# A graph network on one core: tails in seven sets, part rows for the second gathered chunk, the input norm between one-hot groups

## The chip, the cores and the metric

The kernel runs on one core of a Trainium2 chip. The metric is the device time in microseconds of one execution. The engines are named as the profile names them: PE (matrix products; PEld is its weight load), DVE (vector), ACT (scalar), POOL (which also issues the indirect gathers) and SP (which issues all other transfers).

## The reference

There are 3125 nodes of 128 numbers and 103,125 edges, sorted by destination, self loops among them.

```python
h = maximum(layernorm(x), 0)
for W_l, W_r, b in layers_max:                    # two "max" layers
    aggr = segment_max(h[src], dst)
    o = aggr @ W_l + b + h @ W_r
    h = relu(o / maximum(norm(o), 1e-12))
x = x + h
h = maximum(layernorm(x), 0)
for w, sw, b in layers_sum:                       # two "sum" layers, 8 relations
    xt = einsum('nd,rde->rne', h, w)
    h = relu(segment_sum(xt[rel, src], dst) + h @ sw + b)
return x + h
```

## The kernel before

Nodes are cut into 25 tiles of 128 source rows and 125 windows of 25 destination nodes. The program is written out by hand: each engine runs its own list of instructions in order, and semaphores alone tie the lists together. Its stages, in order of time:

- **Prepare** (0 to about 181 us, `pre_dve`). DVE works out, for each edge, its place among the edges of its window, and fields of bf16 numbers per edge (`lane`, `tile`, `b`, `cell`, and so on). A sum over checks (`bad`) gives a flag; with a flag of 0 the fast program runs (`fast_*`), otherwise a general one.
- **Fields and input norm.** PE turns ten fields (L1919), ACT copies each out of PSUM (L1808). DVE then does the layer norm of the input in whole passes of 128x3200 (L2191 to L2198), and `split` cuts `h` into three bf16 parts that sum to it (`h_parts`). PE turns `h` (`turn_h`) into `hT`.
- **One-hot groups** (`make_hots`, ten of them, 0 to 4 for the max layers, 5 to 9 for the sum layers). DVE makes `hots`, PE multiplies them (L1944, 200 products for each group), ACT copies the results to `max_st` or `sum_st`. So lists of lanes per window and tile come about, which go to DRAM (`V_d`, `lane_d`, `key_d`) and come back as lists. Edges that find no place in them are "leftovers": they stand in a list of up to 176 per window (max) or 192 (sum), and are gathered one list position at a time, for all windows at once.
- **Max layer** (twice). 50 slabs: SP loads `V_d` row k broadcast to all partitions into a ring of 4 (L1647), ACT (two steps, L1859 and L1863) or, for each third slab, DVE (L2297) makes a one-hot of it, PE multiplies it with `h_parts` in two halves (L1974), DVE takes the running maximum into `acc` (L2328). Beside it POOL gathers leftover rows (L1773), 16 to a group and 4 groups to the ring, and DVE scans them (L2311, two between halves). SP stores each scanned group of 16 to `rows_d` (L1638).
- **Tail of a max layer.** When all groups are stored, POOL gathers the last row of each node's run (`ends`, 25 gathers, L1780); PE turns them, DVE merges them into `acc` (L2342), PE computes `acc @ W_l + hT @ W_r` (L1987, L1988), and DVE adds the bias, squares, sums, scales, and (second layer) adds `x` and does the layer norm, each in whole passes of 3200 columns; then `split` and `turn_h`.
- **Sum layer** (twice). For each of 125 windows: 6 chunks are gathered by products (L2010, 24 instructions), ACT copies them out (L1890), DVE makes 8 masks `M` and copies the last window's sums (L2405), PE adds 6 chunks by 18 products (L2024) and the leftovers by 6 (L2034): two chunks of 128 rows with three parts each, fetched by two POOL gathers (L1790, L1793). Every 16 windows `close` applies the relation weights (L2047).

Between the one-hot groups and the first slab, SP, DVE and PE turn the sum layers' lists (L1625 to L1632, L1952 to L1957, L2283 to L2287), and only then (`prep_done`) do POOL and SP begin with the max layer.

Of the kernel before, what the change touches and what calls it, by code (L numbers as in the profile page):

```python
# [1298 lines left out]
LIST = 192  # L1299
LPH, LPL = 12, 16  # L1300
# [13 lines left out]
FIELDS = ("lane", "tile", "b", "cell", "mhi", "mlo", "c", "key", "shi", "slo")  # L1314
LROWS = 16
LGROUPS = LCAP // LROWS
LRING = 4
# [25 lines left out]
def leftover_slab(g):  # L1343
    return (41 * g) // 10 + 3


def made_by_vector(k):
    return k % 3 == 2
# [6 lines left out]
def build(nc, x, src, dst, edge_type_8, W_l1, W_r1, sb1, W_l2, W_r2, sb2, w1, sl1, rb1, w2, sl2, rb2, out):  # L1355
    inputs = (x, src, dst, edge_type_8, W_l1, W_r1, sb1, W_l2, W_r2, sb2, w1, sl1, rb1, w2, sl2, rb2, out)
    with ExitStack() as ctx:
# [68 lines left out]
        st = sb(ctx, "st", [P, 4, NT])  # L1426


        with ExitStack() as scope:
            fw = {f: sb(scope, f"w_{f}", [P, RAW], BF16) for f in FIELDS}  # L1430
# [42 lines left out]
            bad = sb(scope, "bad", [P, 8])  # L1473


        with ExitStack() as scope:
# [3 lines left out]
            max_st = sb(scope, "max_st", [P, NW * (NB + 2 * LPL)], BF16)  # L1480
            sum_st = sb(scope, "sum_st", [P, NW * 2 * CAP], BF16)
            lists = sb(scope, "lists", [P, 3, LIST], BF16)
            lists_s = sb(scope, "lists_s", [P, 3, LIST], BF16)
            keys_w = sb(scope, "keys_w", [P, FT * CAP], BF16)
            lst_a = sb(scope, "lst_a", [P, LIST])
            lst_b = sb(scope, "lst_b", [P, LIST])
# [6 lines left out]
        prep = hots[1][:, :, :].rearrange("p c n -> p (c n)").bitcast(F32)  # L1493
        x0, cen0, sq0, rest0 = [prep[:, i * NPAD:(i + 1) * NPAD].rearrange("p (i d) -> p i d", d=D) for i in range(4)]
        h0 = sum_st[:, :].bitcast(F32)[:, 0:NPAD].rearrange("p (i d) -> p i d", d=D)
# [45 lines left out]
        prep_done = sem("prep_done")  # L1541
# [9 lines left out]
        rows_stored = [sem(f"rows_stored{s}") for s in range(LRING)]  # L1551
        end_in = sem("end_in")
        ends_full, merged = sem("ends_full"), sem("merged")
        o_full, o_done = sem("o_full"), sem("o_done")
        x2_in = sem("x2_in")
        v2_in = [sem(f"v2_in{s}") for s in range(2)]
# [10 lines left out]
        def flagged(eng):  # L1567
            eng.wait_ge(flag_ready, 1)
            return eng.value_load(flag_i[:, :], min_val=0, max_val=1 << 20)

# [17 lines left out]
        def fast_sp(sp):  # L1588
            x_tiles = x[0:FT * P, :].rearrange("(i l) d -> l i d", l=P)
            rest_n = NODES - FT * P  # L1590
            sp.dma_start(x0[:, 0:13, :], x_tiles[:, 0:13, :]).then_inc(x_in, 16)
            sp.dma_start(x0[:, 13:FT, :], x_tiles[:, 13:FT, :]).then_inc(x_in, 16)
            sp.wait_ge(x_pad, 1)
            sp.dma_start(x0[0:rest_n, FT, :], x[FT * P:NODES, :]).then_inc(x_in, 16)
# [9 lines left out]
            for l in range(2):  # L1604
                sp.dma_start(rows_d[l][NW * LCAP:NW * LCAP + 1, :], zero_rows[0:1, 0:2 * D].bitcast(F32)).then_inc(zero_out, 16)
# [885 lines left out]
```

## Time and profile before

| | us |
|---|---|
| Median of 3 runs | 2159.81 (2158.07 to 2160.25) |
| Profiled execution, own time | 2161.88 |
| its span in the profile | 2159.9 |
| PE busy | 1600.7 (74%) |
| DVE busy | 1459.8 (68%) |
| ACT busy | 1059.1 (49%) |
| POOL busy | 931.0 (43%) |

The busy shares are averages over stages with different limits; the granted clock of PE is 1.00 where it has 2.4 GHz and 0.5 where it has 1.2 GHz. A row of the timeline names its start, its duration, the engine, the line of the kernel before, the operation, output and inputs, the number of merged instructions, and in brackets the idle time before it with what ended it.

### The profile page before, as it was taken

The numbers are of one execution on the slowest core, as the hardware profiler recorded it, in microseconds if no ns is written. First come the engines' busy times: TensorE is split into PE (matmuls) and PEld (weight loads), VectorE is DVE, ScalarE is ACT, GpSimd is POOL, SyncE is SP. The second block draws the span as 40 slices with busy tenths as digits, with TensorE's granted clock in tenths as the row PEclk, the third lists the DMA queues.
The fourth block names the chain that finished last, engine by engine and source line by source line (L and its number), as shares of the span: only waits on it lengthen the run. The fifth ranks groups of instructions, "written<-read, shape, count | busy, mean of one in ns | idle before, by whom it ended". The sixth has DMA issues, their size and how long they took to land.

```text
span 2159.9 us, 43885 instructions
## 1 busy us (share of the span) xinstructions
PE 1600.7 (74%) x17157; PEld 1158.4 (54%) x17157; DVE 1459.8 (68%) x4115; ACT 1059.1 (49%) x1767; POOL 931.0 (43%) x956
## 2 busy tenths in 40 slices
PE   0001488647888736888823699999998699999998
PEld 0001488643444334444413577777776577777776
DVE  2996999916999737989927555555554555555554
ACT  0002100008787407767601566666666466666664
POOL 4000000007777135777440555555553555555553
PEclk9998555558999967999966799999999799999999
DMA  1001000027787307777510633333331533333332
GB/s 48 0 0 52 24 2 13 1 43 271 259 261 260 125 25 243 246 249 256 183 50 0 205 106 115 109 103 115 114 91 34 194 100 114 115 99 113 115 90 64
DMA packets 104487, 248.76 MB, mean 115 GB/s; under 512 B 34146, under 2 KB 64704, under 8 KB 101522
## 3 DMA queue, kind: packets, MB, share of 16 engines
q1 hardware_dynamic: 66816, 169.38, 21.9%
q0 software_dynamic: 37456, 76.49, 13.6%
q8 instruction: 137, 2.24, 0.4%
q14 instruction: 78, 0.64, 0.1%
HBM read 212.08 MB, written 33.72 MB: 114 GB/s over the span
## 4 chain that ended last, share of the span: by engine, by line
PE 45%; DVE 24%; issue 19%; POOL 6%; DMA 4%; ACT 1%; SPq 1%; DVEq 0%; POOLq 0%; ACTq 0%
PE ps L2024 19%; PE ps L2010 13%; DVE acc L2328 11%; PE ps L2034 6%; PE ps L2047 4%; POOL ring L1773 3%; DVE ring L2311 2%; POOL ends L1780 2%; DVE run_f L2093 1%; PE ps L1974 1%; DVE hot_ring L2297 1%; DMA rows<-ring 1%; DMA ring<-table,list_idx 1%; DVE add_f L2091 1%; POOL raw L1747 1%
## 5 line engine op out<-in xcount | busy, mean ns | idle before, releaser
L1890 ACT CAST R<-ps 128x384 bf16<-128x384 f32 x1500 | 598.1, 507 | 262.7 <-PE ps L2010 262.7
L1974 PE MATMUL ps<-hot_ring,h_parts 128*128 128x391 bf16 x2400 | 441.2, 335 | 94.0 <-DVE acc L2328 58.0
L2024 PE MATMUL ps<-M,R 128*128 128x200 bf16 x4500 | 431.1, 250 | 1.0 <-issue 1.0
L2024 PEld LDWEIGHTS ps<-M,R 128*128 128x128 bf16 x4500 | 374.2, 98 | 82.0 <-issue 78.5
L1773 POOL DMA_INDIRECT ring<-table,list_idx x352 | 353.4, 1004 | 149.9 <-issue 105.0
L1790 POOL DMA_INDIRECT RL<-table,lidx_t x250 | 237.0, 948 | 363.5 <-PE ps L2034 308.4
L1974 PEld LDWEIGHTS ps<-hot_ring,h_parts 128*128 128x128 bf16 x2400 | 223.9, 99 | 311.3 <-issue 121.4
L2405 DVE COPY S<-ps 128x200 f32<-128x200 f32 x250 | 91.8, 367 | 391.1 <-PE ps L2034 391.1
L2328 DVE TENSOR_TENSOR acc<-acc,ps 128x1564 f32<-128x1564 f32 x196 | 347.9, 1777 | 6.7 <-PE ps L1974 6.5
L2010 PE MATMUL ps<-h_parts,hot 128*32 128x384 bf16 x6000 | 293.2, 331 | 44.3 <-issue 22.9
L1793 POOL DMA_INDIRECT RL<-table,lidx_t x250 | 266.6, 1067 | 77.3 <-issue 77.3
L2388 DVE TENSOR_SCALAR M<-key_no,key_t 128x200 bf16<-128x200 bf16 x1500 | 293.3, 286 | 0.0
L1863 ACT ACTIVATE hot_ring<-dist,one_c 128x3128 bf16<-128x3128 bf16 x67 | 194.4, 2902 | 86.7 <-PE ps L1974 85.5
L1944 PE MATMUL ps<-hots 128*128 128x41 bf16 (+1 forms) x2000 | 175.1, 268 | 62.7 <-DVE hots L2246 62.7
L1859 ACT ACTIVATE dist<-v_ring,minus_lane 128x3128 bf16<-128x3128 bf16 x67 | 194.4, 2902 | 52.2 <-DMA v_ring<-V_d 46.7
L2010 PEld LDWEIGHTS ps<-h_parts,hot 128*32 128x32 bf16 x6000 | 139.3, 97 | 142.2 <-issue 85.2
L1944 PEld LDWEIGHTS ps<-hots 128*128 128x128 bf16 x2000 | 173.2, 150 | 64.6 <-DVE hots L2246 37.1
L2034 PE MATMUL ps<-M,RL 128*128 128x200 bf16 x1500 | 169.6, 249 | 0.0
L2311 DVE SCALAR_TENSOR_TENSOR ring<-ring,list_same 125x128 f32<-125x128 f32 x352 | 123.3, 350 | 14.5 <-DMA ring<-table,list_idx 8.2
L2034 PEld LDWEIGHTS ps<-M,RL 128*128 128x128 bf16 x1500 | 131.8, 98 | 0.0
L1912 PE MATMUL ps<-bad,ones 128*1 128x1 f32 x2 | 0.2, 164 | 168.2 <-DVE bad L2177 168.2
L1758 POOL MEMSET x<- 128x128 f32 x1 | 0.2, 204 | 281.1 <-DVEq L2288 281.1
(256 smaller groups left out, 1177.7 us busy)
## 6 DMA issues: line engine op xcount, KB each, us to landing
v_ring<-V_d SPq DMA_DIRECT2D x100, 781.2 KB, 6.7
v<-lane_d SPq DMA_DIRECT2D x62, 768.0 KB
rows<-ring SPq DMA_DIRECT2D x22, 1000.0 KB
RL<-table,lidx_t POOLq DMA_INDIRECT x500
ring<-table,list_idx POOLq DMA_INDIRECT x352
table<-h_parts SPq DMA_DIRECT2D x2, 2304.0 KB
table<-sum_st SPq DMA_DIRECT2D x1, 1536.0 KB
table<-h_m SPq DMA_DIRECT2D x1, 1536.0 KB
```

The costliest lines, as they stand in the source:

```text
L1773: pool.indirect_dma_start(out=ring[:, s, k, :], out_offset=None, in_=table[l], in_offset=bass.IndirectOffsetOnAxis(ap=list_idx[:, at:at + ...
L1790: pool.indirect_dma_start(out=RL[:, s, 0, :], out_offset=None, in_=table[2 + m], in_offset=bass.IndirectOffsetOnAxis(ap=lidx_t[:, 0, w:w + ...
L1793: pool.indirect_dma_start(out=RL[:, s, 1, :], out_offset=None, in_=table[2 + m], in_offset=bass.IndirectOffsetOnAxis(ap=lidx_t[:, 1, w:w + ...
L1859: act.activation(dist[:, :], v_ring[:, kk % VRING, :], ACT.Square, bias=minus_lane1[:, :]).then_inc(dist_ready, 1)
L1890: act.copy(R[:, n % RRING, :], ps[:, n % GRING, 0:3 * D]).then_inc(r_ready, 1)
L1944: mm = pe.matmul(ps[:, 4 * (sg % 2) + i, v * width:(v + 1) * width], buf[:, 0:P, c], buf[:, HI_ROWS:HI_ROWS + width, c], start=(j == 0), s ...
L1974: mm = pe.matmul(ps[:, 4 * half + n, 0:BANK_N], h_parts[:, i, part, :], hot_ring[:, kk % HRING, c:c + BANK_N], start=(part == 0), stop=(pa ...
L2010: mm = pe.matmul(ps[t * CAP:(t + 1) * CAP, n % GRING, 0:3 * D], hot2[:, ss % 3, c:c + CAP], h_parts[:, 4 * q + t, :, :].rearrange("p c d - ...
L2024: mm = pe.matmul(ps[:, 6, 0:NKEYS], R[:, n % RRING, part * D:(part + 1) * D], M[:, ww % MRING, q, :], start=(q == 0 and part == 0), stop=F ...
L2034: mm = pe.matmul(ps[:, 6, 0:NKEYS], RL[:, s, c, part * D:(part + 1) * D], M[:, ww % MRING, CHUNKS + c, :], start=False, stop=(c == 1 and p ...
L2328: dve.tensor_tensor(part, part, full, ALU.max).then_inc(acc_done, 1)
L2388: dve.tensor_scalar(M[:, ww % MRING, q, :], key_no[:, :], key_t[:, q, w:w + 1], None, ALU.is_equal)
```

## The change

Five things are changed.

1. **Input norm between one-hot groups.** The fields are turned in another order, and the first group starts with each field as it is copied. The norm's passes stand behind groups 1, 2, 3, 5, 7 and 9 (`input_norm`). `x` is loaded into the memory of `hT`, which is turned only in the first tail.
2. **Start of the first max layer.** The loads of `V_d` and the one-hots of slabs 0 and 1 (now both by DVE) wait only for `pads_clear` 1, which POOL gives when group 8 has been multiplied. The sum lists' stores and loads stand in SP's queue behind four and eight of the slabs' loads, and their turning behind the first tail. POOL's gathers wait for the last group's products (before: for `prep_done`).
3. **Row stores in pieces.** Leftover rows are stored 4 at a time (44 stores a layer, before 11), and each of the 25 gathers of `ends` waits only for the pieces that its node can need. A check in the preparation (three passes of 1024 columns and two small operations) makes sure that the bound holds.
4. **Tails in seven sets.** Bias and `hT @ W_r` are put into PSUM before the merge is complete (`self_product`), and what follows runs by sets of four tiles with ACT taking the squares.
5. **Part rows.** The sum list holds at most 170 entries; the 42 behind the first 128 are gathered as three rows of 128 numbers each, one row for each part, so that the second chunk takes 1 product instead of 3.

```diff
 def made_by_vector(k):
-    return k % 3 == 2
+    return k % 3 == 2 or k < 2
...
+            def input_norm(sg):
+                if sg == 1:
+                    dve.wait_ge(x_in, 48)
+                    step(dve.tensor_reduce(st[:, 0, :], h0, AX.X, ALU.add))
+                    step(dve.tensor_scalar(st[:, 0, :], st[:, 0, :], -1.0 / D, None, ALU.mult))
+                if sg == 2:
+                    step(dve.tensor_tensor(h0, h0, over(st[:, 0, :]), ALU.add))
+                if sg == 3:
+                    step(dve.tensor_tensor(sq0, h0, h0, ALU.mult))
+                    dve.tensor_reduce(st[:, 1, :], sq0, AX.X, ALU.add).then_inc(sq_ready, 1)
+                if sg == 5:
+                    dve.wait_ge(root_ready, 1)
+                    step(dve.reciprocal(st[:, 3, :], st[:, 2, :]))
+                    dve.scalar_tensor_tensor(out=h0, in0=h0, scalar=0.0, in1=over(st[:, 3, :]),
+                                             op0=ALU.max, op1=ALU.mult).then_inc(h_ready, 1)
...
+            pool.wait_ge(scat_full, SLOT_CHUNKS - PARTS)
+            pool.memset(v_ring[:, :, NODES:NC], 0.0).then_inc(pads_clear, 1)
...
                 for b in range(NB):
+                    need = pieces_for_end(b)
+                    for piece in range(pieces_for_end(b - 1) if b else 0, need):
+                        s, n = ring_use(l, piece // GROUP_PIECES)
+                        pool.wait_ge(rows_stored[s][piece % GROUP_PIECES], 16 * (n + 1))
...
+                self_product(*QUADS[0])
+                turn_ends(*QUADS[0])
+                for q in range(1, 5):
+                    turn_ends(*QUADS[q])
+                    self_product(*QUADS[q])
+                self_product(*QUADS[5])
+                turn_ends(*QUADS[5])
+                turn_ends(*QUADS[6])
+                pe.wait_ge(merged, 7 * (l + 1))
+                for q in range(6):
+                    merged_product(*QUADS[q])
+                self_product(*QUADS[6])
+                merged_product(*QUADS[6])
...
+                if l == 0:
+                    stages = (norm_sum, next_h, rest, third_part)
+                else:
+                    dve.wait_ge(table_out[1], 112)
+                    stages = (norm_sum, centred, variance, layer_normed, rest, third_part)
+                for at in range(7 + len(stages) - 1):
+                    for lag in range(len(stages)):
+                        if 0 <= at - lag < 7:
+                            stages[lag](*QUADS[at - lag])
...
-                    for c in range(2):
-                        for part in range(3):
-                            mm = pe.matmul(ps[:, 6, 0:NKEYS], RL[:, s, c, part * D:(part + 1) * D],
-                                           M[:, ww % MRING, CHUNKS + c, :], start=False, stop=(c == 1 and part == 2))
+                    for part in range(3):
+                        pe.matmul(ps[:, 6, 0:NKEYS], RL[:, s, 0, part * D:(part + 1) * D],
+                                  M[:, ww % MRING, CHUNKS, :], start=False, stop=False)
+                    pe.matmul(ps[:, 6, 0:NKEYS], RL[:, s, 1, 0:D], M[:, ww % MRING, CHUNKS + 1, :],
+                              start=False, stop=True).then_inc(s_full, 1)
```

PE, from the last one-hot group to the first tail, before. `keys_w`, `lists_s` and `lst_b` are the sum lists:

```order
L1944 MATMUL ps<-hots 128x48 x1000
L1952 MATMUL ps<-ident_b,keys_w 128x128 x6
L1953 MATMUL ps<-ident_b,lists_s 128x128
L1954 MATMUL ps<-ident_b,lists_s 64x128
L1956 MATMUL ps<-ident,lst_b 128x128
L1957 MATMUL ps<-ident,lst_b 64x128
L1974 MATMUL ps<-hot_ring,h_parts 128x391 x1200
L1981 MATMUL ps<-ident,ends 128x125 x25
L1987 MATMUL ps<-w_l,acc 128x128
L1988 MATMUL ps<-w_r,hT 128x128
```

And in the changed program; `hT` holds the untransposed input here:

```order
L2017 MATMUL ps<-hots 128x48 x1000
L2063 MATMUL ps<-hot_ring,h_parts 128x391 x1200
L2029 MATMUL ps<-ident,hT 128x128 x25
L2069 MATMUL ps<-b_max,ones 128x512
L2072 MATMUL ps<-w_r,hT 128x128 x4
L2086 MATMUL ps<-ident,ends 128x125 x8
L2069 MATMUL ps<-b_max,ones 128x512
L2072 MATMUL ps<-w_r,hT 128x128 x4
L2086 MATMUL ps<-ident,ends 128x125 x4
```

The lists no longer stand between the last group and the slabs, and products with `w_r` stand ahead of and between the turned `ends`.

SP in the changed program, from the input's table to the first stores of scanned rows (before, the stores and loads of the sum lists and of `x` stood ahead of all loads of `v_ring`):

```order
L1631 DMA table<-hT 53x128
L1684 DMA v_ring<-V_d 128x3125 x4
L1647 DMA lane_d<-sum_st 24x125x32
L1648 DMA key_d<-sum_st 24x125x32
L1651 DMA left_s_d<-sum_st 12x125x16 x3
L1684 DMA v_ring<-V_d 128x3125 x4
L1655 DMA lists_s<-left_s_d 125x3x192
L1656 DMA keys_w<-key_d 125x768
L1660 DMA x<-in_x 128x24x128
L1661 DMA x<-in_x 53x128
L1684 DMA v_ring<-V_d 128x3125 x3
L1668 DMA rows<-ring 125x512
```

Four slabs' loads stand ahead of the lists' stores, four more ahead of their loads.

DVE in the middle of the first tail, before (whole passes):

```order
L2348 TENSOR_TENSOR o_t<-ps,b_max 128x128
L2351 TENSOR_TENSOR rest_m<-o_t 128x3200
L2352 TENSOR_REDUCE st<-rest_m 128x25
L2354 TENSOR_SCALAR st<-st 128x25
L2355 RECIPROCAL st<-st 128x25
L2357 SCALAR_TENSOR_TENSOR h_m<-o_t,st 128x3200
L2203 TENSOR_TENSOR rest_m<-h_m,h_parts 128x3200
```

and one full step of the changed program:

```order
L2493 TENSOR_REDUCE st<-rest_m 128x4
L2497 TENSOR_SCALAR st<-st 128x4
L2498 RECIPROCAL st<-st 128x4
L2499 SCALAR_TENSOR_TENSOR h_m<-ps,st 128x512
L2525 TENSOR_TENSOR rest_m<-h_m,h_parts 128x512
L2530 TENSOR_TENSOR h_parts<-rest_m,h_parts 128x4x128
```

Each step works on four sets at once, each set one stage further than the next.

## Rows read from the trace of the kernel before

**Rows 1.** Busy time in stretches: length, engine us (count), PE clock, DMA share, GB/s

```profile
220.00:300.00 80.00, 46.79 (x577) 46.47 (x578) 76.59 (x429) 8.73 (x26) 0.00 (x0) 0.51 0.01 2
...
1400.00:1600.00 200.00, 200.00 (x2736) 152.51 (x2735) 114.01 (x516) 135.11 (x338) 112.25 (x112) 1.00 0.36 112
```

**Rows 2.** Timeline, a pass of 1024 columns (start, us, engine, line)

```profile
98.71 1.22 DVE L2162 TENSOR_REDUCE bad<-nth 128x1 f32<-128x1024 int32 x1
```

**Rows 3.** Timeline, fields, input norm, first one-hot group

```profile
187.29 1.02 ACT L1808 COPY t_lane<-ps 128x1000 bf16<-128x1000 bf16 x1 [0.56 <-PE ps L1919]
...
195.21 3.49 DVE L2191 TENSOR_REDUCE st<-hots 128x25 f32<-128x3200 f32 x1 [13.85 <-DMA hots<-in_x]
...
226.64 1.54 DVE L2224 TENSOR_SCALAR hots<-t_mhi 128x200 bf16<-128x200 bf16 x12
```

**Rows 4.** Timeline, last one-hot group to the first slab

```profile
438.33 18.69 PE L1944 MATMUL ps<-hots 128*128 128x48 bf16 x200 [1.21 <-DVE hots L2246]
...
480.25 0.95 POOL L1773 DMA_INDIRECT ring<-table,list_idx  x1 [0.41 <-issue]
...
497.91 17.28 PE L1974 MATMUL ps<-hot_ring,h_parts 128*128 128x391 bf16 x88 [20.80 <-ACT hot_ring L1863]
```

**Rows 5.** Page, transfers of slab rows: KB each, median us to landing

```profile
v_ring<-V_d SPq DMA_DIRECT2D x100, 781.2 KB, 6.7
```

**Rows 6.** Timeline, scans, gathers and a one-hot in the max layers

```profile
516.76 0.73 DVE L2311 SCALAR_TENSOR_TENSOR ring<-ring,list_same 125x128 f32<-125x128 f32 x2
...
822.82 0.94 POOL L1773 DMA_INDIRECT ring<-table,list_idx  x1 [42.76 <-DMA table<-h_m]
...
828.16 7.05 PE L1974 MATMUL ps<-hot_ring,h_parts 128*128 128x391 bf16 x26 [8.39 <-DVE hot_ring L2297]
...
850.08 0.74 DVE L2311 SCALAR_TENSOR_TENSOR ring<-ring,list_same 125x128 f32<-125x128 f32 x2 [2.46 <-DMA ring<-table,list_idx]
...
868.24 1.03 DVE L2297 TENSOR_SCALAR hot_ring<-v_ring,lane 128x3128 bf16<-128x3128 bf16 x1
868.35 1.74 POOL L1773 DMA_INDIRECT ring<-table,list_idx  x1 [0.30 <-issue]
```

**Rows 7.** Line L1773, and waits (us in total, times, longest)

```profile
L1773 POOL DMA_INDIRECT ring<-table,list_idx x352: 940/944/3959, 480.3 to 1053.2; - x176
...
DVE ring L2311 <- DMA ring<-table,list_idx: 8.2, 4, 4.8
```

**Rows 8.** Timeline, tail of the first max layer

```profile
745.16 1.78 DVE L2328 TENSOR_TENSOR acc<-acc,ps 128x1564 f32<-128x1564 f32 x1 [0.23 <-PE ps L1974]
...
781.69 4.76 PE L1981 MATMUL ps<-ident,ends 125*128 125x125 f32 x25 [36.57 <-DMA ends<-rows,end_idx]
...
810.57 3.49 DVE L2357 SCALAR_TENSOR_TENSOR h_m<-o_t,st 128x3200 f32<-128x3200 f32 x1
```

**Rows 9.** Timeline, tail of the second max layer

```profile
1086.95 1.78 DVE L2328 TENSOR_TENSOR acc<-acc,ps 128x1564 f32<-128x1564 f32 x1 [0.23 <-PE ps L1974]
...
1206.45 4.03 PE L2010 MATMUL ps<-h_parts,hot 128*32 128x384 bf16 x48 [21.42 <-DVE hot L2380]
```

**Rows 10.** Timeline, operations like the new ones, at full clock

```profile
1660.03 4.64 PE L2047 MATMUL ps<-S,w_rel 128*128 128x325 f32 x16 [0.46 <-DVE S L2405]
...
1665.85 2.95 PE L2068 MATMUL ps<-ident,hT 128*128 128x128 f32 x25 [0.62 <-ACT hT L1881]
...
1669.02 0.69 DVE L2413 TENSOR_TENSOR rest_s<-ps,h_parts 128x512 f32<-128x512 f32 x1 [0.57 <-ACT h_parts L1898]
```

**Rows 11.** Groups of ACT: table loads (there are two such rows)

```profile
L1815 ACT ACT_TABLE_LOAD x1 | 1.3, 1283 | 0.0
```

**Rows 12.** Timeline of a window of a sum layer

```profile
1452.22 0.68 PE L2034 MATMUL ps<-M,RL 128*128 128x200 bf16 x6
...
1452.83 1.16 PE L2010 MATMUL ps<-h_parts,hot 128*32 128x384 bf16 x24
...
1453.92 1.72 PE L2024 MATMUL ps<-M,R 128*128 128x200 bf16 x18
```

More of the change, by code:

```diff
@@ L1640, in max_layer, with store_rows @@
+            def store_rows(l, piece):
+                g, j = piece // GROUP_PIECES, piece % GROUP_PIECES
+                s, r0 = ring_use(l, g)[0], PIECE_ROWS * j
+                rows = rows_d[l][1:1 + NW * LCAP, :].rearrange("(p w r) d -> p w r d", w=NW, r=PIECE_ROWS)
+                sp.wait_ge(scanned, LCAP * l + PIECE_ROWS * (piece + 1))
+                sp.dma_start(rows[piece], ring[0:NW, s, r0:r0 + PIECE_ROWS, :]).then_inc(rows_stored[s][j], 16)
             def max_layer(l):
                 stored = 0
+                if l == 0:
+                    sp.wait_ge(pads_clear, 1)
@@ L1866, in fast_act @@
             max_layer(0)
[L1867 to L1868 removed]
+            tail(0)
             max_layer(1)
[L1870 to L1872 removed]
+            tail(1)
             act.wait_ge(pads_clear, 4)
@@ L1976, in max_layer, with self_product @@
                         mm.then_inc(slab_full, 1)
-                pe.wait_ge(end_in, 16 * NB * (l + 1))
-                pe.wait_ge(acc_done, 2 * SLABS * (l + 1))
+                def self_product(q, i0, t):
+                    if l == 0:
+                        pe.wait_ge(hT_out, INPUT_ORDER.index(q) + 1)
+                    pe.matmul(ps[:, q, 0:t * P], ones[0:1, :], b_max[l][0:1, :].unsqueeze(1).broadcast_to([1, t, D]),
+                              start=True, stop=False)
+                    for i in range(t):
+                        pe.matmul(ps[:, q, i * P:(i + 1) * P], hT[:, (i0 + i) * P:(i0 + i + 1) * P], w_r[l][:, :],
+                                  start=False, stop=False)
@@ new lines, in merged_product, with turn_ends @@
+                def merged_product(q, i0, t):
+                    for i in range(t):
+                        mm = pe.matmul(ps[:, q, i * P:(i + 1) * P], acc[:, (i0 + i) * P:(i0 + i + 1) * P], w_l[l][:, :],
+                                       start=False, stop=(i == t - 1))
+                    mm.then_inc(o_full, 1)
+                def turn_ends(q, i0, t):
+                    if q >= 2:
+                        pe.wait_ge(merged, 7 * l + q - 1)
+                    pe.wait_ge(quad_in[q], 16 * t * (l + 1))
+                    for i in range(t):
+                        mm = pe.transpose(ps[:, 6 + q % 2, i * P:i * P + NW], ends[0:NW, i0 + i, :], ident[0:NW, 0:NW])
+                    mm.then_inc(ends_full, 1)
```

439 lines of the change are left out of this document (262 added, 177 removed).

## The prediction

> **What bounds the kernel now.** I read the busy time in stretches first, then the chain of waits in order of time to find the holes, then the timeline of each hole. Four kinds of stage show. While the one-hot groups are made, DVE is busy 76.6 of 80 us and PE runs at the lower of its two clocks [rows 1]: DVE's bound. In a max layer a slab takes about 5.0 us, again of DVE's time, but POOL's gathers follow close behind. In a sum layer PE is busy 200 of 200 us [rows 1]. Between these stand holes in which all engines but one wait: the end of PE's last one-hot group to its first slab (438.33 + 18.69 = 457.0 to 497.9, 40.9 us) [rows 4], the end of the first layer's last maximum to the first gather of the second layer (746.9 to 822.8, 75.9 us) [rows 6, 8], and the end of the second layer's last maximum to the first gather product of the sum layers (1088.7 to 1206.5, 117.7 us) [rows 9]. The sum is made against the profiled execution (span 2159.9, own time 2161.9), which lies 2.1 us over the median, 2159.8; the gain is taken from the median.
>
> **Preparation and input norm.** The check adds three passes of 1024 columns and two small operations. One such pass takes 1.22 us [rows 2]; with one narrow-type pass at a third of that, and 0.4 for the small ones, 3.3 us, all on the path. DVE's first one-hot group starts at 226.64 now; in the new order it starts when the first field is copied, 187.29 + 1.02 = 188.3 [rows 3], plus 3.3, so 191.6: 35.0 earlier. The seven whole passes (3.49 each with 0.04 between) and small operations, 25.3 us, do not vanish but move between the groups. What vanishes is the wait for `x` and ACT. Net gain 35.0 - 25.3 = 9.7. ACT's share (root, two casts) lands between its evictions, a group or two ahead of DVE's need.
>
> **Start of the first layer.** The slab rows are loaded, and slabs 0 to 2 made one-hot, while PE still multiplies group 9, since POOL's signal comes after group 8 (18.7 us earlier), and a load takes 6.7 us [rows 5] and a one-hot 1.03 [rows 6]. DVE's last norm pass (3.5) is hidden there too. So PE starts its first slab 0.9 us after its last group: 40.9 - 0.9 = 40.0 gained. What is late next is POOL. Today its first gather (480.25) leads the first slab by 17.7 us [rows 4]; then they start together. Sixteen gathers take 20.8 us and some 4 to land, so the first scan can run 23.8 us after the first slab; it wants to run at 516.76 - 497.91 = 18.9 [rows 4, 6]: 4.9 late. A gather then takes 1.30 us over the layer: in the second layer 176 of them run from 822.82 to 1053.2 [rows 6, 7], 1.32 each with one long one. A group of 16 is 20.8 against DVE's 4.1 slabs of 5.02, 20.6, and at the worst point, the ninth group after the first (only 36 slabs on, 180.6 us, against 187.2), 6.6 more has been lost. Together +11.5. The second layer of today is the witness: POOL leads by 5.3 there, and DVE waits 8.2 us in four waits, the first of 2.46 [rows 6, 7]. The lists' stores now in front of the fifth slab load (some 10 us of SP's queue) and `x` delay that slab about as much as the gathers delay it; the two waits overlap, and I add nothing.
>
> A row bears on this: a gather that falls on DVE's one-hot takes 1.74 us, where the median is 0.94 [rows 6, 7]. The Trainium skill, SBUF — State Buffer, section "SBUF: two separate sides", has the rule: a VectorE operation in a two-port mode holds a port pair that GpSimd needs to write the descriptors of its gathers, and one blocks the other. The trace agrees. By that rule the start, where POOL leads by nothing, pays for each blocked gather; without it groups would take 20.0, the drift of 6.6 would go, and the sum would be 1989.
>
> **First tail.** Today POOL begins the 25 `ends` only after the last store has landed, and PE turns the first at 781.69, 34.8 after the last maximum [rows 8]. In pieces, the 20 first can be issued during the last 37 us of the layer, when POOL has no leftovers to gather; the last piece is scanned about 8 us before the end, so the last of `ends` arrives some 1 to 2 us after it, beneath PE's new work. That work: turning the input 3.0 (25 in 2.95 [rows 10]), own products of six sets at 1.8 each (a bias of 512 columns at the 1.72 ns per column of the 325-column product, 0.56 [rows 10], and four of 128 at 0.22), turning the ends 3.0: 17.2 until the merge is done, and 18.1 for the first finished set. Then DVE does for each full set four operations of 512 columns (0.69 from PSUM [rows 10], 0.56 by the share of a whole pass, so 0.65) and two small of 0.2: 3.0 us. ACT needs 2.6 beside it. The `h` of the last set comes 37 us after the last maximum, its store lands by 40. So 75.9 becomes 40: 35.9 gained. The sum lists' turning (about 4 us, DVE and PE) ends at 43 and hides beneath the load of the next slab row, issued at 37.5 and there at 45. The second layer keeps its length, 265.9 from POOL's first gather to the last maximum, since POOL again bounds it; each group's three more waits could add 1 to 2 us.
>
> **Second tail.** Without the input's turning the first set is ready at 15.2. A set costs DVE nine operations of 0.65 and four small, 6.65 us, 41.6 for 6.25 sets; the ramp at both ends, where DVE and ACT hand each set back and forth, adds 5. The last part is ready at 62, the small last store and the load of `v` (768 KB, like a slab's 6.7 [rows 5]) bring PE's first product to 71: 117.7 - 71 = 46.7 gained.
>
> **Sum layers.** A window of 3.254 us is 24 gathering, 18 and 6 adding products. The 18 take 1.55 us by their starts, 0.086 each; the last 6 take 0.61 from 1452.22 to 1452.83, 0.102 each with the change of tile [rows 12]. Two go: 0.172 by the first, 0.203 by the second. ACT (2.4 of 3.25), DVE (2.1 to 3.1) and POOL (2.5) fit into 3.08 on average [rows 1]. I take 0.172 x 250 = 43; the other end is 51, and nothing is lost unless an engine becomes late.
>
> **Sum.** 9.7 + 40.0 - 11.5 + 35.9 + 46.7 + 43 = 163.8. Profiled 2161.9 - 163.8 = 1998.1; median 2159.8 - 163.8 = 1996.
>
> **Rivals.**
> - The sets pay for the hand-overs. Each of 11 steps in the first tail and 12 in the second waits for the other engine in turn; at 1 us each, 22 to 23 us come back: 2019. For it: DVE waits 0.3 to 0.6 us for ACT at each set in the one place where sets are used today [rows 10]. Against: several sets are in flight.
> - POOL isn't late in the first layer, or the sum layers save 0.203: 1996 - 11 = 1985, or 1988, or both, 1977. Against: the second layer's waits.
> - Table loads. `Square` and `Sqrt` alternate in the tails; if each change loaded a table at 1.28 us [rows 11], ACT would need 5.2 a set in the first and 8.8 in the second tail, more than DVE: +30, 2026. Against: the whole trace has two loads, though a `Sqrt` stands between the slabs' `Square`s. The Trainium skill, ScalarE: Activation LUTs, section "What ACT_TABLE_LOAD costs", says to batch functions by set; here they seem to share one.
> - Slower than before: SP's queue. 44 stores that wait for scans now stand between slab loads, one for each. If SP's lead over DVE is eaten up, each slab lasts from one load's issue to its landing. It decides from 1.64 us a slab on (163.8 over 100 slabs), 5.02 to 6.66, which is just the 6.7 of one landing [rows 5]: 2164 or more. Against: a piece is scanned some three slabs before its store comes up.
> - It doesn't do what it says: the tighter bounds (170 list entries, 42 more rows) send the flag to the general program. Counted on the drawn edges, the fullest window has 158 entries in the sum list and 170 of 176 in the other. Time unknown, surely slower.
>
> **How the numbers follow.** Forecast 0.63; hand-overs 0.15; less lateness 0.15; table loads 0.02; SP's queue 0.035; general program 0.005; no change at all 0.01. The range goes from 1973 (both parts of the second rival and a tail a few us shorter) to 2026 (hand-overs and 7 us more, or the table loads). The kernel's measurement tells 0.2%, about 4 us, from no change. Faster 0.95, same 0.01, slower 0.04.
>
> **What would show it.** In the profile of the changed kernel: the first one-hot operation near 192, the first slab near 449, right behind the last group's product; DVE's first scan waiting some 5 us for the ring, and more such waits up to 11; no wait of PE for `ends`; POOL's second layer beginning 40 us after the last maximum; 71 us from the second layer's last maximum to the first gathering product; windows of 3.08 us. The prediction is wrong if DVE's waits for ACT in the tails sum to over 15 us, if waits for the slab rows stand in the max layers' chain, or if the sum layers' window stays above 3.15.

## The result and the profile after

| | before | changed |
|---|---|---|
| Median | 2160.0 us (4 runs, 2158.1 to 2160.8) | 2000.0 us (4 runs, 1994.0 to 2009.0) |
| Profiled execution: own time, span | 2161.9, 2159.9 | 2003.0, 2001.2 |

The ratio is 0.9264, 95% interval 0.9226 to 0.9302. 160.0 us are gained by the medians, where 163.8 were forecast. The four runs of before lie within 3 us, those of the changed kernel within 15; the eleven runs of before beside the first experiments lie within 8 (2156.1 to 2163.9), so the spread has about doubled.

The places of the sum, in the timeline of the changed kernel (start, us, engine, line; to be laid beside [rows 3, 4, 6, 8, 9]):

```profile
191.28 1.54 DVE L2352 TENSOR_SCALAR hots<-t_mhi 128x200 bf16<-128x200 bf16 x12 [7.21 <-ACT t_mhi L1855]
...
425.34 18.74 PE L2017 MATMUL ps<-hots 128*128 128x48 bf16 x200 [1.22 <-DVE hots L2376]
...
444.57 1.81 PE L2063 MATMUL ps<-hot_ring,h_parts 128*128 128x391 bf16 x5 [0.49 <-ACT sum_st L1879]
...
704.22 1.78 DVE L2464 TENSOR_TENSOR acc<-acc,ps 128x1564 f32<-128x1564 f32 x1 [0.23 <-PE ps L2063]
...
733.60 5.62 PE L2077 MATMUL ps<-w_l,acc 128*128 128x128 f32 x48 [1.24 <-DVE acc L2484]
...
754.99 0.94 POOL L1818 DMA_INDIRECT ring<-table,list_idx  x1 [49.06 <-DMA table<-h_m]
...
1017.57 1.78 DVE L2464 TENSOR_TENSOR acc<-acc,ps 128x1564 f32<-128x1564 f32 x1 [0.23 <-PE ps L2063]
...
1089.74 2.75 PE L2130 MATMUL ps<-h_parts,hot 128*32 128x384 bf16 x32 [10.36 <-DVE hot L2566]
```

A stretch is read as a difference of such starts and ends. This gives the ledger, all from the profiled executions:

| Stretch | before | changed | gained | forecast |
|---|---|---|---|---|
| to the first slab's product | 497.9 | 444.6 | 53.3 | 49.7 (9.7 + 40.0) |
| first layer, to the end of its last maximum | 249.0 | 261.4 | -12.4 | -11.5 |
| first tail, to POOL's first gather | 75.9 | 49.0 | 26.9 | 35.9 |
| second layer, to the end of its last maximum | 265.9 | 264.4 | 1.5 | 0 |
| second tail, to the first gathering product | 117.7 | 70.4 | 47.3 | 46.7 |
| sum layers, to the end | 953.5 | 911.5 | 42.0 | 43 |

One row misses by 9 us, the first tail. The windows over it (length, busy us of PE, PEld, DVE, ACT, POOL, the granted clock, DMA share, GB/s), and one over the same piece of the second tail:

```profile
706.00:715.00 9.00, 8.94 (x58) 6.73 (x59) 4.25 (x12) 3.30 (x7) 0.00 (x0) 1.00 0.03 8
715.00:733.00 18.00, 17.36 (x53) 11.04 (x51) 3.68 (x4) 0.00 (x0) 0.00 (x0) 0.53 0.00 0
...
1019.40:1037.00 17.60, 16.25 (x91) 10.71 (x92) 6.80 (x7) 0.00 (x0) 0.31 (x1) 1.00 0.01 4
```

PE is busy 17.4 of 18 us in the second window, at a granted clock of 0.53: it fell from 2.4 to 1.2 GHz at about 715.6, while PE shows no gap. PE's timeline there shows where, and what each group costs at either level:

```profile
711.93 1.12 PE L2069 MATMUL ps<-b_max,ones 1*128 1x512 f32 x2
712.99 1.16 PE L2072 MATMUL ps<-w_r,hT 128*128 128x128 f32 x8
713.98 0.59 PE L2086 MATMUL ps<-ident,ends 125*128 125x125 f32 x4
714.50 1.12 PE L2069 MATMUL ps<-b_max,ones 1*128 1x512 f32 x2
...
718.39 2.07 PE L2069 MATMUL ps<-b_max,ones 1*128 1x512 f32 x2
720.39 2.08 PE L2072 MATMUL ps<-w_r,hT 128*128 128x128 f32 x8
722.26 1.04 PE L2086 MATMUL ps<-ident,ends 125*128 125x125 f32 x4
723.23 2.07 PE L2069 MATMUL ps<-b_max,ones 1*128 1x512 f32 x2
```

From one bias to the next a full set with its ends is 2.57 us (711.93 to 714.50) at the upper level, and 4.84 (718.39 to 723.23) at the lower. At the upper level the forecast has 1.8 + 0.48 = 2.28. No idle time stands before the turned `ends`, so PE doesn't wait for them here.

The sum layers' window, PE:

```profile
1300.26 1.16 PE L2130 MATMUL ps<-h_parts,hot 128*32 128x384 bf16 x24
1301.35 1.72 PE L2144 MATMUL ps<-M,R 128*128 128x200 bf16 x18
1302.91 0.42 PE L2153 MATMUL ps<-M,RL 128*128 128x200 bf16 x3
1303.16 0.25 PE L2155 MATMUL ps<-M,RL 128*128 128x200 bf16 x1
1303.34 1.16 PE L2130 MATMUL ps<-h_parts,hot 128*32 128x384 bf16 x24
```

1303.34 - 1300.26 = 3.08 us, as forecast, with no idle time in brackets; four adding products stand where [rows 12] has six.

### The profile page after: what moved, and what is told of

It reads as the page before. It is cut to its first block, busy times and chain, and to the rows that moved or that the text cites. A ratio compares the mean times of both kernels' runs of the same rounds, so it can differ in the third digit from the quotient of the medians.

```text
span 2001.2 us, 43243 instructions
## 1 busy us (share of the span) xinstructions
PE 1571.0 (79%) x16685; PEld 1111.1 (56%) x16685; DVE 1461.0 (73%) x4227; ACT 1065.1 (53%) x1826; POOL 939.6 (47%) x956
## 4 chain that ended last, share of the span: by engine, by line
PE 47%; DVE 29%; POOL 13%; issue 8%; DMA 3%; ACT 0%; SPq 0%; DVEq 0%; POOLq 0%; ACTq 0%
PE ps L2144 21%; PE ps L2130 14%; POOL ring L1818 12%; DVE hots L2352 6%; DVE acc L2464 5%; PE ps L2167 4%; PE ps L2153 3%; DMA ring<-table,list_idx 2%; DVE run_f L2213 1%; PE ps L2155 1%; DVE ring L2447 1%; PE ps L2072 1%; DVE add_f L2211 1%; PE ps L2069 1%; DVE hots L2374 1%
## 5 line engine op out<-in xcount | busy, mean ns | idle before, releaser
L1818 POOL DMA_INDIRECT ring<-table,list_idx x352 | 349.0, 992 | 156.3 <-issue 105.5
L1839 POOL DMA_INDIRECT RL<-table,lidx_t x250 | 265.9, 1064 | 78.9 <-issue 78.9
L1903 ACT ACTIVATE hot_ring<-dist,one_c 128x3128 bf16<-128x3128 bf16 x65 | 188.6, 2902 | 96.6 <-PE ps L2063 95.5
L1899 ACT ACTIVATE dist<-v_ring,minus_lane 128x3128 bf16<-128x3128 bf16 x65 | 188.6, 2902 | 26.9 <-DMA v_ring<-V_d 21.1
L2153 PE MATMUL ps<-M,RL 128*128 128x200 bf16 x750 | 105.2, 249 | 0.0
```

What stands on the lines that cost most here:

```text
L1818: pool.indirect_dma_start(out=ring[:, s, k, :], out_offset=None, in_=table[l], in_offset=bass.IndirectOffsetOnAxis(ap=list_idx[:, at:at + ...
L1839: pool.indirect_dma_start(out=RL[:, s, 1, 0:D], out_offset=None, in_=table[2 + m].rearrange("n (c d) -> (n c) d", c=3), in_offset=bass.Ind ...
L1899: act.activation(dist[:, :], v_ring[:, kk % VRING, :], ACT.Square, bias=minus_lane1[:, :]).then_inc(dist_ready, 1)
L1903: act.activation(hot_ring[:, kk % HRING, :], dist[:, :], ACT.Relu, bias=one_c[:, :], scale=-1.0).then_inc(hot_a, 1)
```

## The experiments

Each is the changed kernel with one edit (three of them have two or three). They ran in three batches on three chips, beside which the kernel before took 2159.8, 2161.1 and 2160.3 us, so medians of different batches can be compared to about 1 us. Two open questions: why the first tail takes 9 us more and the runs differ by 15, and what paces the max layers. The letters are those of the expectations on record.

**The same kernel again** (`after_again`, five runs), as the measure for the others.

> The changed kernel once more, unedited, as the measure for the others of this batch and to see how far its executions spread (its first four lay between 1994 and 2009 us). Theory A, the spread and part of the first tail's miss come from PE's clock: in the first tail of the profiled run the granted clock falls from 1.00 to 0.50 between 715 and 733 us, and there 9 us more pass than the prediction counted. By A the profile either shows the fall again and 49 us from the last maximum to the second layer's first gather, or shows no fall and about 40. Rival B, the fall is an effect of the work in this tail and comes each time at the same place. Time: 1994 to 2009 by both.

Measured: 2002.8 us (1996.0 to 2004.1), ratio 0.9263 (0.9247 to 0.9279). This time the first tail lost less (42.7 us to POOL's first gather, between the 49 and the 40 that theory A allows) and the second more. Windows of the second tail:

```profile
1011.00:1019.00 8.00, 7.68 (x33) 5.47 (x34) 2.75 (x4) 0.00 (x0) 0.31 (x1) 0.79 0.03 9
1019.00:1037.00 18.00, 17.34 (x53) 11.04 (x51) 3.65 (x4) 0.00 (x0) 0.00 (x0) 0.53 0.00 0
```

So the drop isn't tied to a place (B falls): it can come in either tail. It is measured best as the stretch from the last maximum to the first product with `w_l`:

| Run | span | first tail | second tail | span less both |
|---|---|---|---|---|
| changed | 2001.2 | 27.6 | 17.0 | 1956.6 |
| again | 2001.9 | 21.3 | 26.3 | 1954.3 |
| `first_by_act` | 1994.8 | 19.9 | 18.6 | 1956.3 |
| `one_turn` | 2000.0 | 26.1 | 18.6 | 1955.3 |
| `rows_32` | 1995.8 | 19.9 | 20.2 | 1955.7 |
| `bias_full` | 1990.8 | 17.6 | 16.5 | 1956.7 |
| `scan_later` | 1996.3 | 22.8 | 30.5 | 1943.0 |
| `full_and_later` | 1973.9 | 17.6 | 14.8 | 1941.5 |

The last column stays within 2.4 us over the first six rows, whose spans differ by 11.1: what differs between them lies in these two stretches.

**`bias_full`: the bias by 128 rows instead of one.** The product has the same columns and adds the same numbers (the unit matrix instead of a row of ones).

```diff
-pe.matmul(ps[:, q, 0:t * P], ones[0:1, :], b_max[l][0:1, :].unsqueeze(1).broadcast_to([1, t, D]),
+pe.matmul(ps[:, q, 0:t * P], ident[:, :], b_max[l][:, :].unsqueeze(1).broadcast_to([P, t, D]),
```

> The bias products of the tails take all 128 rows (identity times the broadcast bias, exactly the same numbers) instead of 1 row. Theory A1: PE's clock falls in the first tail because the one-row products count as little work; then the clock stays at 1.00 until the merge, the tail from the last maximum to the second layer's first gather takes 40 us instead of 49, and the time falls by 9 us. Theory A2: the turning of the input and the end of the slabs bring the fall; then it stays where it is and the time is the same within 3 us.

Measured: 1991.5 us, and five runs within 1.5 us (1991.1 to 1992.6); ratio 0.9220 (0.9208 to 0.9233), clear of that of the same kernel again. POOL's first gather comes 38.9 us after the last maximum (745.25 - 706.3), where the forecast has 40. The same set in PE's timeline, and the two stretches as windows:

```profile
711.75 1.03 PE L2069 MATMUL ps<-b_max,ident 128*128 128x512 f32 x2
712.62 1.05 PE L2072 MATMUL ps<-w_r,hT 128*128 128x128 f32 x8
713.51 0.59 PE L2086 MATMUL ps<-ident,ends 125*128 125x125 f32 x4
713.93 1.03 PE L2069 MATMUL ps<-b_max,ident 128*128 128x512 f32 x2
```

```profile
706.30:723.90 17.60, 16.20 (x111) 13.10 (x111) 8.76 (x16) 3.30 (x7) 0.12 (x1) 1.00 0.01 4
1008.80:1025.30 16.50, 15.14 (x86) 11.49 (x86) 6.88 (x7) 0.00 (x0) 0.10 (x1) 0.90 0.01 4
```

A set is 2.18 us, not 2.57, at the same granted clock of 1.00: 0.39 less. Part of the cost of a one-row product is thus no matter of the clock. The weight loads show it. In the changed kernel PEld's first load for `w_r` starts with its product:

```profile
712.98 0.97 PEld L2072 LDWEIGHTS ps<-w_r,hT 128*128 128x128 f32 x8 [0.76 <-issue]
```

and in `bias_full` it starts 0.43 us ahead of its product (712.62 above), while the bias still runs:

```profile
712.19 0.19 PEld L2072 LDWEIGHTS ps<-w_r,hT 128*128 128x128 f32 x1 [0.24 <-issue]
```

The Trainium skill, TensorEngine Tiling (Array Packing), section "Key Properties", says that changing the tiling mode drains TensorE. These rows agree, if a product of few rows counts as such a change: nothing is loaded ahead across it.

The other part is the clock, which stayed at 1.00 through the first tail and fell only briefly in the second, behind a wait of 1.88 us at the end of the last slab. Its bias products there, the first set's at the lower level, the second's at the upper:

```profile
1008.81 1.92 PE L2069 MATMUL ps<-b_max,ident 128*128 128x512 f32 x2 [1.88 <-DVE acc L2464]
...
1013.18 1.03 PE L2069 MATMUL ps<-b_max,ident 128*128 128x512 f32 x2
```

Twelve sets at 0.39 are 4.7 of the 11.3 us between the medians; the rest, some 6, is by that estimate the clock's.

**`rows_32`: 32 rows.** `ident[0:32, :]` and `b_max[l][0:32, :]`; 96 of 128 nodes get no bias.

> The bias is added by products of 32 rows instead of 1 (as it is) or 128, all else as in the changed kernel; 96 of each 128 nodes get no bias. Same columns and the same time of each product at full clock. Theory I (the clock falls when only one row of the array is fed, and a few rows are enough against it): 1991 to 1993, narrow between executions, 17 to 18 us from the last maximum to the first merged product in both tails. Rival J (it goes by the share of rows that work): between the two, 1993 to 2002, with executions up to 10 us apart. Rival K (it is not the rows but what stands in them, one row of ones against a unit matrix): as with 128 rows.

Measured: 1997.6 us (1995.7 to 2004.9). One window over the first tail's stretch, with the clock at 1.00:

```profile
706.30:726.20 19.90, 18.46 (x110) 12.75 (x110) 8.61 (x16) 3.30 (x7) 0.20 (x1) 1.00 0.01 4
```

19.9 against 17.6 us at the same clock: 2.3 us, that is 0.39 for each of six sets. The price of the change of shape is the same for 32 rows as for one. The clock fell in the second tail (0.50 from 1014 to 1020, a stretch of 20.2 us) and the runs spread over 9 us again. So 32 rows don't help (I falls), nor is it what stands in the rows (K falls, as the unit matrix stands there too). 1997.6 lies within J's numbers, but its interval, ratio 0.9235 to 0.9270, overlaps that of one row, so that a benefit in proportion to the rows isn't shown. Whether the clock falls for the few rows themselves or for the stop that comes with each change of shape isn't shown either: products of 1 and of 32 rows have both, those of 128 rows neither.

**`one_turn`: are the turned tiles the cause?** Only one tile of each set of the input is turned, so 7 instead of 25 products at the start of the first tail; the others stay unturned.

```diff
-for i in range(t):
+for i in range(1):
```

> In the first tail only 1 tile of each set of the input is turned (the others are left unturned, so the self products use wrong numbers there): 18 fewer transposes of 0.118 us, 2.1 us of PE. Theory A2, the transposes bring the clock's fall in the first tail: without most of them the clock stays at 1.00 through the merge, as in the second tail, and the tail becomes 9 + 2 us shorter, time minus 11. Theory A1 (one-row products) or A3 (the clock falls a fixed while after the slabs' load changes): it falls all the same, time minus 2 to 4.

Measured: 2005.7 us (1994.6 to 2010.7). Stretch and spread are as with all 25, though 1.7 us of work are gone (the first bias starts 1.2 us after the first turned tile, before 2.9), and the clock falls all the same. So A2 falls: the turned tiles of the input are not the cause (the turned `ends`, which stayed, stand in `bias_full` too). A3, a fixed while after the slabs, falls as well: the first tail's fall comes about 9.6 us after the last maximum in the changed kernel, 7.7 here, 16.7 in `after_again`, and not at all in `bias_full`. The 2 to 4 us less of A1 and A3 are lost in the spread.

**`ends_wait_all`: what the part stores are worth.** Each gather of `ends` waits for all pieces.

```diff
-need = pieces_for_end(b)
-for piece in range(pieces_for_end(b - 1) if b else 0, need):
+need = LCAP // PIECE_ROWS
+for piece in range(need if b else 0, need):
```

> Each of the 25 gathers of the ends waits for all pieces, as before the change; the stores stay in pieces of 4 rows. The first gather then starts when the last piece has landed, some 4 us before the last maximum, and the last lands 25 x 1.25 + 2 = 33 us later, 29 us after the last maximum, where the change has it 1 to 2 after. What of that the own products cover is not lost: PE has 20 us (second tail 13) of work ahead of the merge. Theory of the prediction: the tails become 9 to 12 us (first) and 15 to 17 us (second) longer, time plus 24 to 29. Rival: the stores in pieces alone bring the gain, and less than 10 us comes back.

Measured: 2030.2 us (2029.5 to 2032.1), 27.5 over the same kernel again. POOL's timeline ahead of the second tail:

```profile
1024.77 0.94 POOL L1826 DMA_INDIRECT ends<-rows,end_idx  x1 [32.15 <-DMA rows<-ring]
1026.02 0.94 POOL L1826 DMA_INDIRECT ends<-rows,end_idx  x1 [0.31 <-issue]
```

POOL waits 32.15 us, then issues 25 gathers at 1.25 us each, most of them after the last maximum (1027.9). The stretch to the first `w_l` product grows to 34.8 and 34.6 us. So the part stores do bring what the forecast had from them.

**`second_chunk_thrice`: what the two products are worth.** The product of the second gathered chunk is issued three times (its rows are added three times), as many as before the change.

> The product of the second gathered chunk is issued three times (so its rows are added three times over): 500 products of 200 columns more, the number that the change took out, with the small gather left as it is. The prediction's term: 0.086 us each, time plus 43. Rival one: 0.102 each, plus 51. Rival two, the smaller gather brought part of the gain: then plus less than 35 here.

Measured: 2042.3 us (2038.1 to 2060.7), 39.6 over the same kernel again by medians. PE's window:

```profile
1302.67 1.16 PE L2130 MATMUL ps<-h_parts,hot 128*32 128x384 bf16 x24
...
1305.92 1.16 PE L2130 MATMUL ps<-h_parts,hot 128*32 128x384 bf16 x24
```

3.25 us against 3.08, and sum layers of 953.6 against 911.5 in the profiled executions (953.5 before): the two products alone are the 42.

**`scan_later`: do the gathers pace the max layers?** DVE's scans are put two slabs further behind the gathers.

```diff
 def leftover_slab(g):
-    return (41 * g) // 10 + 3
+    return (41 * g) // 10 + 5
```

> Scans of the leftover rows begin two slabs later (at slab 5 instead of 3) in both max layers, at the same rate, so that they end with the last slab. Theory C, POOL's gathers bound both max layers: the layers run late by 12.4 and about 8 us against DVE's own pace, and two slabs of 5.0 us more lead take all of that away in both, less 1 to 2 us for the last stores and the last gathers of ends, which PE needs 10 us or more after the last maximum: the layers become 250 to 251 us long (now 261.4 from first product to last maximum in the first) and the time falls by 15 to 20 us. Rival D, what makes the first layer late is the late loading of slab rows behind the sum lists' stores: then the first layer keeps its length, the second may lose its 8 us, and the time falls by 8 at most.

Measured: 1997.2 us (1995.7 to 2005.1), 5 less where 15 to 20 were expected. The layers had gained it: the first took 257.0 instead of 261.4 to 261.9, the second 253.9 instead of 262.7 to 264.4, and DVE's waits for the ring were down to 0.5 us, from 12.0. The chain of waits by line says the same, first of the changed kernel:

```profile
PE ps L2144 21%; PE ps L2130 14%; POOL ring L1818 12%; DVE hots L2352 6%; DVE acc L2464 5%; PE ps L2167 4%; PE ps L2153 3%; DMA ring<-table,list_idx 2%; DVE run_f L2213 1%; PE ps L2155 1%; DVE ring L2447 1%; PE ps L2072 1%; DVE add_f L2211 
```

then of this one, where the share of the gathers is 2% instead of 12% and DVE's maximum has taken their place:

```profile
PE ps L2144 21%; PE ps L2130 14%; DVE acc L2464 13%; DVE hots L2352 6%; PE ps L2167 4%; PE ps L2153 3%; DVE ring L2447 2%; POOL ring L1818 2%; DVE run_f L2213 1%; PE ps L2155 1%; PE ps L2072 1%; DVE hot_ring L2433 1%; PE ps L2017 1%; PE ps 
```

The table above has what took the gain back, and this is the window over the second tail:

```profile
999.60:1030.00 30.40, 29.21 (x85) 18.31 (x85) 7.19 (x9) 0.00 (x0) 5.52 (x6) 0.50 0.08 24
```

PE ran the whole stretch at 1.2 GHz: 30.5 us instead of 16.5. The clock fell as the first of these products began, at 999.8, behind a wait of PE of 2.49 us; in the second tail of `bias_full` it fell in the same place. So here it isn't the fall that goes with the one-row products, but that the clock doesn't come back: in `bias_full` it was back before the second set. Whether all this came by the edit or by the spread, one pair had to tell.

**`full_and_later` and `full_scan4`: the bias by 128 rows, and the scans two slabs or one slab later.**

> The changed kernel with both edits that had gained something: the bias by 128 rows, and the scans of the leftovers two slabs later. Theory E (the later scans save 15 us of the max layers, 5 in the first and 10 in the second, and gave most of it back only because PE then ran its tails at the lower clock, 30.5 us from the last maximum to the first merged product where the bias by 128 rows has 16.5): the bias by 128 rows keeps the clock up here too, so 1991.5 - 15 = 1976.5, plus 0 to 3 since the last scans stand nearer to the end; 1976 to 1980, within 2 us between executions. Rival F (the later scans themselves slow the tail, by the last gathers of ends that come late): the second tail stays near 80 us and the time is 1985 to 1990.

> The bias by 128 rows, and the scans one slab later instead of two. Theory E (the distance between a gather's issue and its scan decides the waits of DVE, 7 us in the first layer with a distance of 3 slabs and none with 5): half or more of the gain, 1981 to 1986. Rival F (late ends): the same as with two slabs or better, as the last scan stands further from the end.

Measured: 1978.5 us (1975.6 to 1979.7), ratio 0.9156 (0.9144 to 0.9169), and 1982.3 us (1979.5 to 1984.5), ratio 0.9171 (0.9159 to 0.9184). The second tail's stretch in `full_and_later`:

```profile
994.90:1009.70 14.80, 13.47 (x86) 10.37 (x86) 7.47 (x9) 0.00 (x0) 5.51 (x6) 1.00 0.16 48
```

14.8 us, with the same scans and the same six gathers of `ends` in it as in the window of 30.4 above. Late ends cost nothing (F falls); 13 us of the 15 are kept. One slab later (`full_scan4`) keeps 9: its second layer is 257.9 us long, against 254.3 with two slabs and 263.5 in `bias_full`. `full_and_later` beats both kernels, the one before by 8.4%, the changed one by 1.2% (0.9156 / 0.9263).

**`first_by_act` and `full_later_act`: is the early first slab worth its 6 us?** ACT makes slabs 0 and 1 one-hot again.

```diff
-    return k % 3 == 2 or k < 2
+    return k % 3 == 2
```

> The one-hots of slabs 0 and 1 are made by ACT again (two operations of 2.9 us each, after its last eviction), so the first product of the max layer starts about 5.9 us later than now (444.6, so 450). Theory C, POOL bounds the layer from its own start, which does not move: the last maximum stays where it is within 1 us and the time does not change. Rival D, DVE and the slab rows bound the layer: all of the 5.9 us is lost, time plus 6.

> Both edits, and slabs 0 and 1 made one-hot by ACT as in the kernel before, so that PE starts its first slab some 6 us later (450.1 instead of 444.0). Theory G (the start of the first slab sets the end of the first layer once no scan waits): last maximum and total 4 to 6 us later than in the kernel with both edits, 1981 to 1985. Rival H (the first layer is held by its first loads, 3.7 us at the third slab, and the early start is waited away there): last maximum at the same time, total within 1.5 us. The alternative runs already showed H with the scans at their old place: first product 450.1 against 444.0, last maximum 706.5 against 705.9.

Measured: 2006.9 us (1996.6 to 2017.4; ratio 0.9297, 0.9273 to 0.9321) and 1978.0 us (1977.0 to 1979.1). The second is the clear one (H holds, G falls): PE's first slab product starts at 450.16 instead of 444.12, the last maximum starts at 700.25 instead of 699.90, and the times are the same. Where the 6 us went in this pair stands in PE's timelines, first of `full_and_later`:

```profile
444.12 18.55 PE L2063 MATMUL ps<-hot_ring,h_parts 128*128 128x391 bf16 x96 [0.49 <-ACT sum_st L1879]
466.88 3.45 PE L2063 MATMUL ps<-hot_ring,h_parts 128*128 128x391 bf16 x10 [4.20 <-ACT hot_ring L1903]
```

then of `full_later_act`:

```profile
450.16 18.70 PE L2063 MATMUL ps<-hot_ring,h_parts 128*128 128x391 bf16 x96 [6.31 <-ACT hot_ring L1903]
469.48 0.83 PE L2063 MATMUL ps<-hot_ring,h_parts 128*128 128x391 bf16 x4 [0.63 <-DVE acc L2464]
```

Four slabs of 24 products run; then the early kernel waits 4.2 us for a one-hot whose slab row came late, and the other doesn't. With the scans and the bias as in the changed kernel the comparison drowns in the spread (4 us slower by medians, the intervals overlap). In the profiled executions the last maximum ends at 706.5 and 705.9 there, as theory C has it, and C's reason is in the trace: the chain of waits of the changed kernel runs through POOL's gathers, without a gap from 444.9 to 629.7 us, and through no slab row. In `full_and_later`, where no scan waits, the chain runs through SP's list transfers and the load of a slab row (issued at 473.9) instead. So two things hold the first layer up: the gathers in the changed kernel, and the slab rows, which cost it 4 to 5 us less. Either of them takes the early start back.

**`sums_late`: move the transfers away from the start.** SP's queue in the changed kernel explains the late row:

```profile
455.37 3.59 SPq L1684 DMA_DIRECT2D v_ring<-V_d  x4
459.01 0.77 SPq L1655 DMA_DIRECT2D lists_s<-left_s_d  x1
459.82 7.00 SPq L1656 DMA_DIRECT2D keys_w<-key_d  x1
...
468.03 8.06 SPq L1661 DMA_DIRECT2D x<-in_x  x1
```

The second four slab rows are issued from 455.37 on, after some 11 us of list stores. The edit moves the stores and loads to slabs 20 and 24.

```diff
-if l == 0 and k == VRING:
+if l == 0 and k == 5 * VRING:
...
-if l == 0 and k == 2 * VRING:
+if l == 0 and k == 6 * VRING:
```

> The sum lists' stores stand before slab load 20 instead of 4 in SP's queue, their loads and the load of x before slab load 24 instead of 8. Theory C (POOL's gathers bound the first layer): the wait of DVE for the fifth slab's rows (5.1 us in the changed kernel) goes, the wait for the first gathered group (0.8) grows to about 5 in its place, and the layer keeps its 261 us: no change within 3 us. Rival D (the slab rows bound it): the layer becomes 5 us or more shorter.

Measured: 2014.9 us (2007.3 to 2022.5), ratio 0.9311 (0.9289 to 0.9332), slower. Neither C nor D has this. The waits of the first layer (us in total, times, longest):

```profile
ACT dist L1899 <- DMA v_ring<-V_d: 40.9, 10, 12.0
DVE hot_ring L2433 <- DMA v_ring<-V_d: 9.5, 2, 8.0
```

against 16.4 in four and 6.8 in two in the changed kernel. In the middle of the layer the same transfers delay the slab rows more: the layer is 267.2 long instead of 261.4. Both tails fell to the lower clock too (27.5 and 29.1); the span less both is 1964.2, some 8 us over the first six rows of the table, and that part doesn't lie in these stretches.

## Why the prediction was right, and where it wasn't

The forecast of 1996 (1973 to 2026) holds 2000.0, and the ledger gives 158.7 where 163.8 were forecast. That the sum is so close is in part luck: the first tail gained 9 us less than forecast, but the start 3.6 and the second layer 1.5 more, and the changed kernel's own runs lie up to 9 us from their median. By its steps:

- **Preparation, input norm, start of the first layer.** 53.3 for 49.7. The first one-hot at 191.28 (191.6 forecast), the first slab 0.5 us after the last group (0.9). The last group ended 3 us earlier than worked out: the step subtracts all seven passes of the norm, 25.3 us, but the seventh (3.5) stands behind the last group, at 425.2 in the trace, beside PE's products, as the next step of the prediction itself says.
- **Lateness of POOL, -11.5.** -12.4 was measured. At the start two waits of DVE follow each other, for a slab row and for the first gathered group:

```profile
466.19 1.03 DVE L2433 TENSOR_SCALAR hot_ring<-v_ring,lane 128x3128 bf16<-128x3128 bf16 x1 [5.12 <-DMA v_ring<-V_d]
...
469.73 0.74 DVE L2447 SCALAR_TENSOR_TENSOR ring<-ring,list_same 125x128 f32<-125x128 f32 x2 [0.82 <-DMA ring<-table,list_idx]
```

  Together they are 5.9 where 4.9 were forecast, and they overlap, as the step says. The chain through the gathers ends with the one that lands at 635.5, close to the ninth group, where the step has its worst point. But the size came out better than its parts: DVE's later waits for gathers in this layer are 2.4 us (3.2 in five, less the first), not 6.6, and with later scans the layer is only 4 to 5 us shorter, since the slab rows then hold it. Some 8 of the 12.4 thus aren't the gathers' alone. The step on the second layer held: 264.4 for 265.9, with 8.8 us of waits for gathers in seven, where before had 8.2 in four. What it didn't see is that the same gathers at the same rate cost nothing when they are scanned two slabs later: that takes 9 to 10 us off this layer.
- **First tail, 26.9 for 35.9.** The step that failed is the own products of six sets at 1.8 each, priced at full clock from rows of 128-row products [rows 10], though the bias is a product of one row. The stretch to the first `w_l` product was put at 18.1 (its parts, 3.0 + 10.8 + 3.0, give 16.8 for the 17.2 that it names). It is 17.6 with a bias of 128 rows, 2.3 more with six products of one row at an unbroken clock of 1.00 (19.9, as in `rows_32` and `first_by_act`), and in the profiled execution some 8 more by the fall of the clock: 27.6. The rest of the tail is 21.4, where 21.9 were forecast. That the bias's rows make the difference is shown; why few rows go with a lower clock is not.
- **Second tail, 47.3 for 46.7**, with a clock that held in that execution, which is luck: in the next one it didn't, and the stretch was 9.3 longer. The forecast had no term for it.
- **Sum layers, 42.0 for 43.** 0.168 a window for 0.172.
- **The rivals.** Hand-overs: DVE's steps in the first tail, one `h_m` to the next, are 2.81 us where the forecast had 3.0, and DVE's waits for ACT are 1.9 us in the first tail and 2.0 in the second, far from the 15 that would have shown the prediction wrong. So it falls:

```profile
741.14 0.69 DVE L2499 SCALAR_TENSOR_TENSOR h_m<-ps,st 128x512 f32<-128x512 f32 x1
...
743.95 0.69 DVE L2499 SCALAR_TENSOR_TENSOR h_m<-ps,st 128x512 f32<-128x512 f32 x1
```

Table loads: two in the whole trace, as before, so that rival falls (the advice that the prediction takes from the Trainium skill, ScalarE: Activation LUTs, stands in the section "Table sets: the hidden batching unit"). SP's queue: what there is of it costs a few us at the start, not 1.64 a slab. Less lateness: the 11 us were lost, as forecast, and the sum layers save 0.168 a window, not 0.203, so both parts fall; `full_and_later` gets 13 us back by an edit of the scans, which the change doesn't have.
- **The spread.** The changed kernel has fourteen sets with a one-row product each; the kernel before has none in its tails. Nine runs of the changed kernel lie within 15 us; the four kernels with 128 rows in their place have 1.5 to 5 us between their five runs.

## What to carry to other kernels

A bias or any other sum that is folded into a chain of full products is cheapest with all 128 rows, though it looks wasteful: here that is worth 11 us of 2003 and most of the spread between runs. When a kernel's runs begin to spread after a change, compare the granted clock by windows in two executions before looking at waits. And before an early start is credited, follow each queue that it needs to its second round: here POOL's gathers would have taken the 6 us back, and without them the slab rows behind the list transfers.

## What the runs showed of the hardware

- A float32 product of one row and 512 columns between 128-row products takes 0.2 us more than one of 128 rows (1.06 to 0.87 from start to start), and the groups behind it 0.1 each; 32 rows cost the same as one.
- With such products PE fell from 2.4 to 1.2 GHz in a stretch that the profile shows busy (8.9 of 9 us, then 17.4 of 18), and in `scan_later` it stayed at 1.2 GHz for over 30 us. With 128 rows the clock fell in this stretch at most right behind a wait of 1.9 us at the end of the last slab, and was back before the second set. A PE that the profile shows busy thus need not keep its clock. What exactly the chip counts isn't shown here, nor why the fall comes in one execution and not in the next.
- The same transfers of lists cost ACT 16.4 us of waits for slab rows in the first layer when they stand before slab loads 4 and 8, and 40.9 before loads 20 and 24. In the queue the stores alone take 10.8 us there (444.5 to 455.3) and 16.8 here (519.8 to 536.7); why isn't shown.
